# Where the low half of a turned neighbour sum is made: VectorE from PSUM, or ScalarE and GpSimd by way of a copy

## The diff under test

VectorE makes the low half: it waits for the high half and subtracts it from `ps_h` in PSUM. It does so for both tiles of step g after the scores of step g+1 and before the elu of step g-2. ScalarE's full copy into `hidden` and GpSimd's subtraction are gone, and TensorE's next turning waits for the low half where it waited for the copy.

```diff
-        h_ready, h_high, h_copied, h_low = sem("h_ready"), sem("h_high"), sem("h_copied"), sem("h_low")
+        h_ready, h_high, h_low = sem("h_ready"), sem("h_high"), sem("h_low")
...
                 def turn_near(g):
                     for b in range(2):
                         pe.wait_ge(weighted, 2 * g + b + 1)
-                        wait(pe, h_copied, 2 * g + b - 1)
+                        wait(pe, h_low, 2 * g + b - 1)
...
+                def low_near(g):
+                    for b in range(2):
+                        dve.wait_ge(h_high, 2 * g + b + 1)
+                        dve.tensor_tensor(turned4[:, g % 2, b, 1].rearrange("p c n -> p (c n)"), ps_h[:, b],
+                                          turned4[:, g % 2, b, 0].rearrange("p c n -> p (c n)"), ALU.subtract).then_inc(h_low, 1)
...
                         weigh_near(g)
                         if g + 1 < G:
                             scores(g + 1)
+                        low_near(g)
                     if 0 <= g - 2 < G:
                         elu(g - 2)
...
                 for g in range(G):
-                    for b in range(2):
-                        pool.wait_ge(h_copied, 2 * g + b + 1)
-                        pool.tensor_tensor(turned4[:, g % 2, b, 1].rearrange("p c n -> p (c n)"), hidden[:, b],
-                                           turned4[:, g % 2, b, 0].rearrange("p c n -> p (c n)"), ALU.subtract).then_inc(h_low, 1)
                     if g + 3 < G:
                         wait(pool, h_ready, 2 * g)
                         gather(pool, m, g + 3)
...
                         act.copy(turned4[:, g % 2, b, 0].rearrange("p c n -> p (c n)"), ps_h[:, b]).then_inc(h_high, 1)
-                        wait(act, h_low, 2 * g + b - 1)
-                        act.wait_ge(h_high, 2 * g + b + 1)
-                        act.copy(hidden[:, b], ps_h[:, b]).then_inc(h_copied, 1)
```

## The program it belongs to

```python
def _L3_gnn_ref(x, adj, W_seq, a1, a2, W_out, b_out):   # N, D_IN, H, DH = 2048, 512, 16, 32
    seq = (x @ W_seq).reshape(N, H, DH)
    score1 = jnp.einsum('nhd,d->hn', seq, a1)
    score2 = jnp.einsum('nhd,d->hn', seq, a2)
    scores = score1[:, :, None] + score2[:, None, :]
    scores = jax.nn.leaky_relu(scores, negative_slope=ALPHA)
    scores = scores + (1.0 - adj)[None, :, :] * MASK_VAL
    attn = jax.nn.softmax(scores, axis=-1)
    hidden = jnp.einsum('hij,jhd->ihd', attn, seq).reshape(N, D_IN)
    hidden = hidden @ W_out + b_out
    return jax.nn.elu(hidden)
```

## Baseline

| what | value |
| --- | --- |
| time, median of 3 | 1558.04 us (1557.56 to 1558.05) |
| the profiled execution's own time | 1557.02 us |
| its span | 1554.8 us |
| TensorE (PE) busy in the span | 1406.5 us (90%) |
| VectorE (DVE) busy | 1126.4 us (72%) |
| ScalarE (ACT) busy | 653.3 us (42%) |
| GpSimd (POOL) busy | 600.1 us (39%) |
| 1480 to 1500 us of the span, in the last stage: DVE, POOL, PE, ACT busy | 19.03, 16.93, 15.78, 8.32 us |
| the same for 1500 to 1520 us | 18.88, 15.08, 17.00, 6.68 us |

### Profiler output for the unedited kernel

The page is one execution under the profiler, slowest core; times in us unless marked ns, Lnnn a source line. Parts: engine busy times, 40 slices in busy tenths (PEclk is TensorE's granted clock), DMA queues, the critical chain, the costliest instruction groups (busy, mean ns, idle before and its releaser), DMA issues. The chain is left out here.

```text
span 1554.8 us, 21927 instructions
## 1 busy us (share of the span) xinstructions
PE 1406.5 (90%) x7355; PEld 697.8 (45%) x7355; DVE 1126.4 (72%) x2939; ACT 653.3 (42%) x948; POOL 600.1 (39%) x1320
## 2 busy tenths in 40 slices
PE   5888729999999998899999999999999999996586
PEld 3544314554455444344454454455544444443343
DVE  5665478888888882447999999998633576768695
ACT  4555324443443412377446755673246122222233
POOL 2323150443134300046266767665163232231881
PEclk9999869999999999899999999999999999998698
DMA  4733354444535231601302121213130433341661
GB/s 156 262 137 145 120 191 149 149 149 156 169 136 182 96 109 37 247 35 48 129 28 95 40 84 69 95 43 132 64 102 1 161 129 142 117 180 42 179 202 64
DMA packets 54569, 185.59 MB, mean 119 GB/s; under 512 B 7090, under 2 KB 7090, under 8 KB 41524
## 3 DMA queue, kind: packets, MB, share of 16 engines
q1 hardware_dynamic: 44948, 160.55, 29.1%
q0 software_dynamic: 3840, 12.98, 3.0%
q10 hardware_dynamic: 5664, 10.62, 1.8%
HBM read 136.29 MB, written 47.84 MB: 118 GB/s over the span
## 5 line engine op out<-in xcount | busy, mean ns | idle before, releaser
L171 PE MATMUL p_out_a<-xa,room 128*128 128x512 f16 x512 | 194.3, 380 | 1.6 <-ACT p_a L1728 1.6
L172 PE MATMUL p_out_a<-xa,room 128*128 128x512 f16 x512 | 194.3, 380 | 0.0
L173 PE MATMUL p_out_a<-xa,room 128*128 128x512 f16 x512 | 194.3, 379 | 0.0
L1152 DVE MAX8 p_cand<-p_below 128x8 f32<-128x64 f32 (+1 forms) x832 | 121.3, 224 | 2.8
L963 ACT ACTIVATE room<-p_logits,p_table 128x2048 f32<-128x2048 f32 x32 | 62.7, 1960 | 139.3 <-DVE p_table L1138 139.3
L986 POOL TENSOR_SCALAR p_table<-p_table 128x2 f32<-128x2 f32 x16 | 10.0, 624 | 277.2 <-ACT room L963 276.6
L171 PE MATMUL l_all<-room,panel 128*128 128x512 f16 x256 | 97.2, 380 | 2.6 <-PEq L96 2.6
L171 PE MATMUL p_out_r<-xv,panel 128*128 128x512 f16 x256 | 97.4, 380 | 0.0
L172 PE MATMUL p_out_r<-xv,panel 128*128 128x512 f16 x256 | 97.4, 380 | 0.0
L173 PE MATMUL p_out_r<-xv,panel 128*128 128x512 f16 x256 | 97.3, 380 | 0.0
L172 PE MATMUL l_all<-room,panel 128*128 128x512 f16 x256 | 97.2, 379 | 0.0
(11 more groups left out here) (395 smaller groups left out, 3550.8 us busy)
## 6 DMA issues: line engine op xcount, KB each, us to landing
panel<-panels SPq DMA_DIRECT2D x32, 1024.0 KB, 4.8
room<-in_adj SPq DMA_DIRECT2D x24, 1024.0 KB, 6.8
room<-in_adj_panels SPq DMA_DIRECT2D x16, 1024.0 KB, 6.5
panels<-panel SPq DMA_DIRECT2D x16, 1024.0 KB, 8.9
near<-in_adj SPq DMA_DIRECT2D x8, 1024.0 KB, 6.9
table<-l_row ACTq DMA_DIRECT2D x16, 264.0 KB, 2.1
n_x<-in_x SPq DMA_DIRECT2D x16, 256.0 KB, 5.5
hu<-n_hu SPq DMA_DIRECT2D x16, 256.0 KB, 2.2
```

Source lines behind the costliest of these rows:

```text
L171: pe.matmul(out, ah, bh, start=start and i == 0, stop=False)
L172: pe.matmul(out, ah, bl, start=False, stop=False)
L173: last = pe.matmul(out, al, bh, start=False, stop=stop and i == n - 1)
L1152: dve.max(self.cand[:, b, g], self.below[:, b, g * self.width:min(N, (g + 1) * self.width)])
```

## A guess before measuring

VectorE was taken to set the pace of the last stage's eight steps. Freeing 17.8 us and adding 14.4 us nets 3.4 us, giving 1554.6 us, with a range of 1552.2 to 1557.6.

## On the chip

The edit hardly moved the run time (-0.26%).

The changed kernel takes 1552.99 us, the median of 12 runs (1549.75 to 1556.45), against 1557.57 us for the kernel before in as many (1554.86 to 1558.82). The ratio is 0.9974, with a 95% interval of 0.9964 to 0.9984. The time of the whole program scatters by more than the change is worth, so the stage that was changed is read by itself.

The account below looks back on a forecast made before the run.

Parts of the forecast that it names:

- VectorE set the pace of the last stage's eight steps: Last stage: VectorE's instructions follow without a gap in steady steps; TensorE, ScalarE and output stores wait for it.
- the freed 2.4 us in seven steps and 0.7 us in the eighth: VectorE's six scalings a step, without GpSimd's subtractions: 3.8 us in place of 6.21 us, 17.8 us freed in all.
- 2.05 us in each of seven steps: VectorE's two new subtractions a step (about 1.25 us) plus the wait for ScalarE's cast: 14.4 us added in all.
- a late second turning: TensorE's second turning ends later, both casts come late, VectorE waits 1.2 us more in seven steps: 8.4 us, about 1563 us.
- 3.4 us: Net gain forecast for the last stage: 17.8 us freed less 14.4 us added on VectorE.
- the last pair of subtractions costs nothing: Eighth step of the last stage: VectorE's pair of subtractions is hidden behind TensorE's last products.

## Review

### Why the prediction was right in direction, too high in its sum, and near in time partly by luck

The changed stage became 1.2 to 1.5 us shorter, and no more, because the change gives VectorE back the 15.6 us in which GpSimd's subtractions had held its scalings, and takes 15.1 us of them again for its own subtractions and their wait. The rest of the 4.6 us between the measured medians (1557.57 and 1552.99 us) is not of the stage.

**What bounds the stage.** The prediction had VectorE set the pace of the last stage's eight steps. It did: with GpSimd's subtractions left out and nothing added a step fell from 11.16 to 8.74 us, in the changed kernel it is 10.76 us, and with VectorE's subtractions moved to where they need not wait it was 9.84 us.

**What the change takes away.** All that the change gains, it gains because GpSimd no longer subtracts. Its two subtractions a step (2.28 us) held one of VectorE's scalings, so that this one took 3.16 us and not 0.68. With only these subtractions dropped from the kernel before, and nothing given to VectorE, the time fell from 1555.67 to 1542.06 us and no scaling was over 0.73 us. With a subtraction that nobody reads put back into the changed kernel, the time rose from 1555.08 to 1571.95 us. Without the copy but with such a subtraction the kernel was slow, and with the copy but without one it was fast, so dropping ScalarE's copy isn't the cause. The Trainium skill, page "SBUF — State Buffer", section "Who interferes with whom", states that "A DVE instruction with two SBUF inputs contends with a GpSimd instruction that reads SBUF". By that rule the scalings and the small score operations are held, and reductions and the new subtraction out of PSUM are not. The traces agree for the first two kinds and for a reduction: 2.64 us against 0.26 for a small score operation, and 0.25 us as ever for a reduction beside the same work. The new subtraction met one of GpSimd's only for its last 0.3 us, with no clear delay (1.29 and 1.33 us a pair), so the runs hardly test that part.

**The step that failed.** The prediction counted the freed 2.4 us in seven steps and 0.7 us in the eighth, and called that 17.8 us; with the terms as given it is 17.5. It took the steady step for all of them. In step 0 GpSimd was still busy with the first gathers, and its first pair ran at 1460.29, in VectorE's step 1. VectorE of the kernel before, its first scalings:

```profile
1450.17 3.74 DVE L2843 TENSOR_TENSOR near<-near,l_weight 128x512 f32<-128x512 f32 x6
...
1458.15 6.17 DVE L2843 TENSOR_TENSOR near<-near,l_weight 128x512 f32<-128x512 f32 x6
```

and GpSimd's first pair:

```profile
1460.29 2.27 POOL L2941 TENSOR_TENSOR panel<-panel 128x512 f16<-128x512 f32 x2
```

Step 0 took 3.74 us before and after: nothing to free. Six steps freed 2.4 to 2.5 us each and the last 0.8 us, 15.6 us in all.

**What the change adds.** The prediction had 2.05 us in each of seven steps, 14.4 us: two subtractions of about 0.62 us from start to start, and the wait for ScalarE's cast. From the last score operation to what follows the subtractions, after less before, it was 1.75, 2.96, 2.20, 2.11, 2.12, 2.10 and 1.83 us, 15.1 us in all. The outlier is step 1. There the second cast waited for TensorE's turning, and VectorE for the cast, in the changed kernel:

```profile
1455.27 5.38 PE L2714 MATMUL l_all<-ident,near 128*128 128x128 f32 x24 [4.30 <-DVE near L2843]
1460.69 0.59 ACT L2989 CAST panel<-l_all 128x512 f16<-128x512 f32 x1 [1.29 <-PE l_all L2714]
1461.31 0.69 DVE L2849 TENSOR_TENSOR panel<-l_all,panel 128x512 f16<-128x512 f32 x1 [1.19 <-ACT panel L2989]
```

TensorE was mostly at 1.2 GHz then (a granted clock of 0.53 from 1455 to 1461 us), and the turning took 5.38 us; at a granted clock of 1.00, one step later, it took 2.78 us. The prediction had named a late second turning, at 1.2 us in each of seven steps, as the strongest danger; it struck once. That the wait is on the path was shown by moving the subtractions behind the elu: 1551.18 us against 1555.08.

**The sum.** Freed 15.6, added 15.1, net 0.5 us. Small terms that the prediction left out add to it: the wait for the second gather is 0.76 us in place of 1.18, a gap of 0.3 us in front of one score operation is gone, and a score operation that ran beside GpSimd's pair takes 0.26 us in place of 0.46. With them the stage gained 1.2 to 1.5 us in its profiles, from 117.9 and 118.0 to 116.5 and 116.7 us. The prediction said 3.4 us. That the last pair of subtractions costs nothing held: from the last scaling to the end of the span it was 26.3 us before and 26.2 us after.

**The time.** The forecast was 1554.6 us, in a range of 1552.2 to 1557.6; 1552.99 us was measured, 4.6 us under the kernel before. In a second comparison of the same two kernels (12 and 20 runs) it was 1555.08 against 1555.67 us, 0.6 us under it. The stage's 1.2 to 1.5 us lies inside the interval of the second (0.9982 to 1.0004) and outside that of the first (0.9964 to 0.9984). So it is luck that the first median shows a gain as large as the forecast's 3.4 us: the stage gives less than half of that. The rest lies ahead of the first gather, in instructions that the change doesn't touch. The start of that gather differs by up to 7.1 us between profiles, and goes with the time that TensorE needs for the same 1060 matmuls of the first 220 us (153.0 to 155.0 us in four profiles, 158.7 to 159.8 us in three). Why an execution falls into one group or the other stays open. The 12 runs of the changed kernel in the first comparison show the same: at a mean clock of 0.963 three took 1555.81 to 1556.45 us, at 0.969 to 0.970 five took 1549.75 to 1552.94 us. Whether the change could move that clock was not tried; the seven profiles speak against it: the first gather began at 1431.3, 1432.8 and 1436.8 us in kernels without the new work of VectorE, and at 1430.7, 1431.8, 1437.6 and 1437.8 us in kernels with it.

### What to carry to other kernels

Before moving a GpSimd operation on SBUF tiles, add up how long it runs and look for VectorE operations of two SBUF inputs that are longer than their siblings by just that: the loss is VectorE's, while GpSimd's own time looks normal and off the path. Handing the work to the bound engine pays only by the difference, here 2.4 us of blocking against 2.1 us of work and wait in a steady step; place it where its input is already there (behind the elu it was worth 3.9 us more). Count such a collision step by step in the timeline, the first and the last step above all, and not by the steady one. When a change is worth less than the program's scatter, measure its stage from a fixed event in the profile.

### What the runs showed that I had not expected

The block fell on large and small VectorE operations with two inputs in SBUF alike. In the changed kernel with the unread GpSimd subtraction put back, one of 96 elements a partition took 6.98 us while six GpSimd subtractions ran in a row, though each took only about 1.2 us. And the block goes both ways. In the kernel before, VectorE's elu operation began at 1521.58 and kept its 1.23 us; GpSimd's pair began at 1521.62 and needed 3.33 us in place of 2.28:

```profile
1521.58 1.23 DVE L2853 SCALAR_TENSOR_TENSOR room<-room 128x1024 f32<-128x1024 f32 x1
```

```profile
1521.62 3.33 POOL L2941 TENSOR_TENSOR panel<-panel 128x512 f16<-128x512 f32 x2 [4.20 <-ACT panel L2989]
```

The Trainium skill, page "SBUF — State Buffer", section "Who interferes with whom", states that "Issue order, not op shape, decides who blocks." These two rows agree with it, but the starts in a profile don't always tell the order: with the unread subtraction put back, VectorE operations recorded at 1460.20, 1490.55 and 1512.27 us were the ones held, though GpSimd's subtractions are recorded only at 1460.51, 1490.79 and 1512.44 us. Why stays open.
